# Edge attention of a graph network: two tiles of edges at a time, gathered in order of relation

**Profile.** The page is one execution under the profiler, slowest core; times in us unless marked ns, Lnnn a source line. Parts: engine busy times, 40 slices in busy tenths (PEclk is TensorE's granted clock), DMA queues, the critical chain, the costliest instruction groups (busy, mean ns, idle before and its releaser), DMA issues. The chain is left out here.

```text
span 1704.5 us, 37188 instructions
## 1 busy us (share of the span) xinstructions
PE 1381.2 (81%) x9583; PEld 1255.1 (74%) x9584; DVE 1263.1 (74%) x5535; ACT 717.6 (42%) x2064; POOL 975.6 (57%) x1030
## 2 busy tenths in 40 slices
PE   1098989897739999999999999999007898888885
PEld 1088888897739999999999998998006777777774
DVE  4377777786526666666679999688884888888886
ACT  0056666665411111111111111111004999999998
POOL 3465555554146555555555556551004989989997
PEclk9999999999969999999999999999557999999998
DMA  5489999999722212111221222121007888988983
GB/s 99 121 252 283 278 281 278 274 288 229 163 73 66 60 48 59 58 56 52 58 59 49 62 59 59 51 59 35 1 1 184 222 224 226 232 231 219 230 230 103
DMA packets 270137, 239.21 MB, mean 140 GB/s; under 512 B 49751, under 2 KB 206761, under 8 KB 270065
## 3 DMA queue, kind: packets, MB, share of 16 engines
q1 hardware_dynamic: 174890, 132.70, 29.2%
q10 hardware_dynamic: 75719, 65.86, 12.7%
q0 software_dynamic: 19456, 39.82, 9.6%
HBM read 159.20 MB, written 78.94 MB: 140 GB/s over the span
## 5 line engine op out<-in xcount | busy, mean ns | idle before, releaser
L1396 DVE SCALAR_TENSOR_TENSOR ae_xt<-ae_typ_b,ae_ps_t 128x256 f32<-128x256 f32 x980 | 389.7, 415 | 147.4 <-PE ae_ps_qkv L1298 146.0
L1298 PE MATMUL ae_ps_qkv<-w_qkv,ae_xt 128*128 128x256 f32 x1960 | 457.0, 380 | 0.0
L1298 PEld LDWEIGHTS ae_ps_qkv<-w_qkv,ae_xt 128*128 128x128 f32 x1960 | 358.6, 191 | 40.9
L1348 ACT ACTIVATE ae_q<-ae_ps_qkv,zero_c 128x128 f32<-128x128 f32 x196 | 72.0, 368 | 598.0 <-PE ae_ps_qkv L1298 598.0
L1270 POOL DMA_INDIRECT ae_rows<-x_d,ae_idx x196 | 185.3, 945 | 230.9 <-DVE ae_idx L1391 222.8
L1295 PE MATMUL ae_ps_qkv<-w_qkv,ae_xt 128*128 128x128 f32 x1960 | 252.0, 276 | 0.0
L843 POOL DMA_INDIRECT n_rows<-in_x,n_idx x196 | 187.7, 957 | 84.5 <-issue 46.2
L1295 PEld LDWEIGHTS ae_ps_qkv<-w_qkv,ae_xt 128*128 128x128 f32 x1960 | 235.5, 193 | 0.1
L1273 POOL DMA_INDIRECT ae_rows<-x_d,ae_idx x196 | 190.7, 973 | 64.7 <-issue 58.5
L1987 POOL TENSOR_TENSOR n_xbeta<-n_xg,bet_b 128x512 f32<-128x512 f32 x98 | 124.5, 1270 | 124.6 <-DMA n_xg<-x_d 124.6
L872 PE MATMUL n_ps_t<-ident,n_xg 128*128 128x128 f32 x784 | 112.0, 287 | 98.0 <-DVE n_onehot L742 97.5
(11 more groups left out here) (193 smaller groups left out, 2399.3 us busy)
## 6 DMA issues: line engine op xcount, KB each, us to landing
n_win<-rows_d SPq DMA_DIRECT2D x392, 65.0 KB
n_win<-att_d SPq DMA_DIRECT2D x392, 65.0 KB
n_xg<-in_x ACTq DMA_DIRECT2D x48, 512.0 KB
x_d<-n_yg ACTq DMA_DIRECT2D x48, 512.0 KB
n_xg<-x_d SPq DMA_DIRECT2D x48, 512.0 KB
out_x<-n_yg SPq DMA_DIRECT2D x48, 512.0 KB
rows_d<-n_rows ACTq DMA_DIRECT2D x49, 260.0 KB, 4.5
ae_typ_b<-typ_d SPq DMA_DIRECT2D x28, 448.0 KB
```

What stands on the lines that cost most here:

```text
L1298: last = nc.tensor.matmul(ps_qkv[u][:, 1:3, :], xt[:, u, r, 0, :], m.w_qkv[:, r, 1:3, :], start=(r == 0), stop=(r == R - 1))
L1396: last = nc.vector.scalar_tensor_tensor(xt[:, u, r, :, :], typ_b[:, j % TURN, None, :].broadcast_to([P, 2, P]), float(r), ps_t[u][:], ALU. ...
```

**Old kernel.**

- median of 3 runs: 1707.51 us (1706.76 to 1707.8)
- the profiled execution, its time: 1706.24 us
- its span in the trace: 1704.5 us
- PE (TensorE matmul) busy: 1381.2 us, 81%
- DVE (VectorE) busy: 1263.1 us, 74%
- ACT (ScalarE) busy: 717.6 us, 42%
- POOL (GpSimd) busy: 975.6 us, 57%

**Reference program.**

```python
for r in range(R):                       # R = 5, x: [50000, 128]
    mask = edge_types == r
    q = jnp.einsum('eh,khd->ekd', x_dst, W_Q[r])
    k = jnp.einsum('eh,khd->ekd', x_src, W_K[r])
    v = jnp.einsum('eh,khd->ekd', x_src, W_V[r])
    logits = (q * k).sum(-1) / scale + attn_bias[r][None, :]
    # softmax over the edges of one target and relation -> attn
    out = out + jax.ops.segment_sum(attn[:, :, None] * v, dst, num_segments=n)
```

**Modification.** Edges are handled in 98 pairs of tiles, 256 edges. `setup` now counts, for each pair, where each relation begins, gives every edge its slot in the order of relation, stores slots and sorted types as bf16, and lays the bias out for all edges as the first value of the logits. In `attend_edges` a one-hot product puts the indices of a pair in order (split in a high and a low part), so the rows are gathered sorted. Each relation is masked and projected only in a stretch `LO[r]:HI[r]` of 128 to 130 columns; the weights are now the stationary side, so the results come out transposed. q times k is summed by head in a product with `by_head`. A last one-hot product, `back`, restores the order of edges for v and logits. If a relation begins outside its stretch, the kernel's general branch is taken. The first part is 84 tiles, the second 112.

```diff
+LO = [max(0, math.floor(GE * r / R - SPREAD[r])) for r in range(R)]
+HI = [min(GE, math.ceil(GE * (r + 1) / R + SPREAD[r + 1])) for r in range(R)]
+    if r < R - 1:
+        HI[r] = max(HI[r], LO[r] + P)
...
 # setup, VectorE
+            for r in range(1, R):
+                last = nc.vector.tensor_scalar(typ_rows[:, r - 1, :], typ_gf, float(r), None, ALU.is_lt)
+            link(last)
+            link(nc.vector.tensor_reduce(starts_g[:], typ_rows, AX.X, ALU.add))
...
+            for r in range(R):
+                one = m.of_type[:, :, r:r + 1].broadcast_to([P, NT, H])
+                bias = bias_in[:, r, None, :].broadcast_to([P, NT, H])
+                if r == 0:
+                    link(nc.vector.tensor_tensor(bias_e[:, 0], one, bias, ALU.mult))
+                else:
+                    link(nc.vector.tensor_tensor(bias_e[:, 1], one, bias, ALU.mult))
+                    link(nc.vector.tensor_tensor(m.logit[:] if r == R - 1 else bias_e[:, 0], bias_e[:, 0], bias_e[:, 1], ALU.add))
...
 # attend_edges, TensorE
-                for r in range(R):
-                    nc.tensor.matmul(ps_qkv[u][:, 0, :], xt[:, u, r, 1, :], m.w_qkv[:, r, 0, :],
-                                     start=(r == 0), stop=(r == R - 1))
-                for r in range(R):
-                    last = nc.tensor.matmul(ps_qkv[u][:, 1:3, :], xt[:, u, r, 0, :], m.w_qkv[:, r, 1:3, :],
-                                            start=(r == 0), stop=(r == R - 1))
+            def place(i, j):
...
+                for b in range(2):
+                    for a in range(2):
+                        last = nc.tensor.matmul(ps_i[:, b, :, :], into[:, u, a, b * P:(b + 1) * P],
+                                                m.edge_hl[:, bass.ds(g * 2 + a, 1), :, :], start=(a == 0), stop=(a == 1))
...
+            def project(i, j, ahead=None):
...
+                pe.wait_ge(masked, done(g))
+                pe.wait_ge(prod_ok, done(g - 1))
+                for k, side in ((0, 1), (1, 0)):
+                    for r in range(R):
+                        last = nc.tensor.matmul(ps_qk[:, k, LO[r]:HI[r]], m.w_qkv[:, r, k, :],
+                                                xt[:, u, side, AT[r]:AT[r + 1]],
...
+                pe.wait_ge(v_ok, done(g - 1))
...
+                for r in range(R):
+                    last = nc.tensor.matmul(ps_v[:, LO[r]:HI[r]], m.w_qkv[:, r, 2, :], xt[:, u, 0, AT[r]:AT[r + 1]],
+                                            start=(r == 0), stop=(r == R - 1), skip_group_check=True)
...
+            def undo(i, j):
...
+                for a in range(2):
+                    for b in range(2):
+                        last = nc.tensor.matmul(ps_out[:, a, :], back[:, u, b, a * P:(a + 1) * P], vl[:, b, :],
+                                                start=(b == 0), stop=(b == 1))
...
+            def finish(i, j):
...
+                for b in range(2):
+                    of = slice(b * P, (b + 1) * P)
+                    nc.tensor.transpose(ps_vl[:, b, 0:F], vt[:, of], m.ident[:])
+                    last = nc.tensor.matmul(ps_vl[:, b, F:F + P], prod[:, of], m.by_head[:], start=True, stop=True)
...
+            def step(i, j, first=False, left=None):
+
+                if left is None or left > 2:
+                    turn(i, j + 2)
+                project(i, j, (i, j + AHEAD_IDX) if left is None or left > AHEAD_IDX else None)
+                if not first:
+                    undo(*(i, j - 1) if j else (i - 1, GTURN - 1))
+                finish(i, j)
...
 # attend_edges, VectorE (step runs these for one pair)
+                    add_bias(*(i, j - 2) if j >= 2 else (i - 1, j - 2 + GTURN))
+                if left is None or left > 1:
+                    mask(i, j + 1)
+                gather_back(i, j)
+                dot(i, j)
+                if left is None or left > AHEAD_IDX + 1:
+                    spread(i, j + AHEAD_IDX + 1)
+                if left is None or left > AHEAD_IDX:
+                    rank(i, j + AHEAD_IDX)
```

More of the change, by code:

```diff
@@ L22 @@
+import math
 import concourse.bass as bass
@@ L76 @@
 REACH = 5
-CUT = NT // TURN // 2 * TURN
+GE = 2 * P
+EDGE_GROUPS = NT // 2
+GTURN = 14
+GHALF = GTURN // 2
+AHEAD_IDX = 5
+CUT = 3 * GTURN * 2
+SPREAD = [5 * (GE * (r / R) * (1 - r / R)) ** 0.5 for r in range(R + 1)]
+LO = [max(0, math.floor(GE * r / R - SPREAD[r])) for r in range(R)]
[4 more added lines that the diff above has]
+    else:
+        LO[r] = min(LO[r], GE - P)
+AT = [sum(HI[k] - LO[k] for k in range(r)) for r in range(R + 1)]
+ROUND_UP = float(1 << 23)
 FAR = [(8, 63), (64, 511), (512, 4095), (4096, EP)]
@@ L81, with fill_step @@
 NPROBE = NEAR + len(FAR) + 1
[L85 to L90, removed]
+FILL = (["equal"] * REACH + ["apart"] + ["line"] * 2 + ["top"] + ["gap"] * 3 + ["max"] * (4 * REACH) + ["less"]
+        + ["gap"] * 4 + ["total"] + ["sum"] * (4 * REACH) + ["invert"] * 4 + ["attn"])
+SOFTMAX_AT = CUT // 2 + 1
+def fill_step(k):
+    return SOFTMAX_AT + 2 * k // 3
+LINES_AT = CUT // 2 + 3
+NEIGHBOURS_AT = fill_step(FILL.index("top")) + 1
+RAISE_AT = fill_step(FILL.index("less")) + 1
+ATTEND_AT = fill_step(len(FILL)) + 2
+BACK_AT = ATTEND_AT - 1
 assert LEAD > max(2 * SHIFTS, TB - 2, WSLOTS - 1, TURN // 2)
@@ L496, in _ @@
             nc.vector.tensor_scalar(m.bias_r[:], bias_in[:], SCALE, None, ALU.mult)
-            nc.vector.tensor_copy(m.bias_1[:], bias_in[:])
+            for r in range(1, R):
+                last = nc.vector.tensor_scalar(typ_rows[:, r - 1, :], typ_gf, float(r), None, ALU.is_lt)
+            link(last)
+            link(nc.vector.tensor_reduce(starts_g[:], typ_rows, AX.X, ALU.add))
+            for r in range(1, R):
+                row, to = m.local_id[0:HALF, 0:GE], sorted_b[:] if r == R - 1 else sorted_r[:, r % 2, :]
+                if r == 1:
+                    link(nc.vector.tensor_scalar(to, row, starts_g[:, 0:1], None, ALU.is_ge))
+                else:
+                    last = nc.vector.scalar_tensor_tensor(to, row, starts_g[:, r - 1:r], sorted_r[:, (r - 1) % 2, :],
+                                                          ALU.is_ge, ALU.add)
+                    link(last) if r < R - 1 else last.then_inc(sorted_ok, 1)
@@ L1215, in attend_edges @@
[L1215 to L1222, removed]
+        rows = sb("ae_rows", [P, GHALF, 2, 2, F])
+        idx = sb("ae_idx", [P, GHALF, 2, 2], I32)
@@ new lines, in attend_edges @@
+        low = sb("ae_low", [P, 2, 2, 2])
+        types = sb("ae_types", [P, 2, GHALF, GE], BF16)
+        slots = sb("ae_slots", [P, 2, GHALF, GE], BF16)
+        into = sb("ae_into", [P, 2, 2, GE], BF16)
+        back = sb("ae_back", [P, 2, 2, GE])
+        xt = sb("ae_xt", [P, 2, 2, AT[R]])
+        qt = sb("ae_qt", [P, GE])
+        vt = sb("ae_vt", [P, GE])
+        prod = sb("ae_prod", [P, GE])
+        vl = sb("ae_vl", [P, 2, F + H])
+        ps_t = [pb(f"ae_ps_t{i}", [P, 2, GE]) for i in range(2)]
@@ new lines, in attend_edges @@
+        ps_qk = pb("ae_ps_qk", [P, 2, GE])
+        ps_vi = pb("ae_ps_vi", [P, 2 * GE])
+        ps_v, ps_i = ps_vi[:, 0:GE], ps_vi[:, GE:GE + 8].rearrange("p (b i k) -> p b i k", b=2, i=2)
+        ps_vl = pb("ae_ps_vl", [P, 2, GE])
+        ps_out = pb("ae_ps_out", [P, 2, F + H])
+        landed = [sem(f"ae_landed{i}") for i in range(GHALF)]
+        types_in = [sem(f"ae_types_in{i}") for i in range(2)]
+        slots_in = [sem(f"ae_slots_in{i}") for i in range(2)]
+        into_ok, placed, low_ok, idx_ok = sem("ae_into_ok"), sem("ae_placed"), sem("ae_low_ok"), sem("ae_idx_ok")
@@ L1226, in attend_edges @@
         apart = sb("ae_apart", [lines, REACH, wide])
[L1227 to L1231, removed]
+        line = prob = sb("ae_line", [lines, H, wide])
+        part = sb("ae_part", [lines, H, P])
+        top = total = sb("ae_top", [lines, H, P])
+        attn = sb("ae_attn", [P, NT - CUT, H])
         ps_line = [pb(f"ae_ps_line{i}", [P, 4, P]) for i in range(2)]
@@ L1269, in _ @@
                     pool.nop(nofuse=True)
[L1270 to L1275, removed]
+                    for b in range(2):
+                        for side in range(2):
+                            nc.gpsimd.indirect_dma_start(
+                                rows[:, s, side, b, :], None, m.x1_d,
+                                bass.IndirectOffsetOnAxis(idx[:, s, b, side:side + 1], axis=0)).then_inc(landed[s], 16)
@@ new lines, in place @@
+            def place(i, j):
+                g, u = i * GTURN + j, j % 2
+                pe.wait_ge(into_ok, done(g))
+                pe.wait_ge(idx_ok, done(g - 1))
+                for b in range(2):
+                    for a in range(2):
+                        last = nc.tensor.matmul(ps_i[:, b, :, :], into[:, u, a, b * P:(b + 1) * P],
+                                                m.edge_hl[:, bass.ds(g * 2 + a, 1), :, :], start=(a == 0), stop=(a == 1))
+                last.then_inc(placed, 1)
@@ new lines, in turn @@
+            def turn(i, j):
```

(198 more changed lines are left out.)

311 lines of the change are left out of this document (199 added, 112 removed).

**Estimate beforehand.** The prediction took TensorE to bound the edge stage and VectorE's chain the setup. From 1707.5 us it took 78 for the edge stage, added 33 for the setup and 8 for the stage's ends: 1670 us, range 1637 to 1705.

**Outcome.** Faster: a run takes 5.9% less time than it did.

The changed kernel takes 1607.39 us (median, 1604.2 to 1615.32) beside 1707.65 us of the kernel before on the same chip: a ratio of 0.941, 95% interval 0.939 to 0.944.

A forecast was written before the change was run, and what follows sets the result against it.

The forecast's parts named there:

- the price of a record: Edge stage, TensorE: 0.128 us per 128-column record and 0.233 per 256-column one before; about 0.12 for each new projection record.
- the new pair: Edge stage: two tiles after the change take TensorE 6.2 us, 0.8 us less for each of 98 pairs, or 78 us.
- row transposes: Edge stage, TensorE: the four row transposes of a pair stay, at 0.6 us.
- head sums and their transposes: Edge stage, TensorE: two new transposes and two head sums add 0.8 us a pair.
- restoring: Edge stage, TensorE: four new products that restore the order of edges add 1.0 us a pair.
- index sums: Edge stage, TensorE: four small new products that build the indices add 0.25 us a pair.
- The old pair: Edge stage of the kernel before: 45.8 tiles in 160 us, so two tiles take 7.0 us.
- the way to 1733 us: Edge stage rival: handover waits of about 0.4 us per step of a pair leave some 15 us saved; slower had chance 0.11.
- The setup: Setup: ranks, sorted types and bias add about 33 us to VectorE's chain, all on the path.
- the longer way to the first rows: Start of the edge stage: the longer way to the first gathered rows costs about 4 us.
- the larger last product: End of the edge stage: the last part grows from 98 to 112 tiles, its 13.2 us product by 1.9 us.
- the drain: End of the edge stage: the drain grows by 2 us.

**Why the prediction was wrong.**

**The main cause of the outcome.** The change makes TensorE's work on two tiles of edges 5.57 us instead of 7.0, because the twenty records in which 256 columns stream, at 0.216 us each, are gone: there are thirty of 128 to 130 columns at 0.111 us, in place of twenty of 128 at 0.112 and twenty of 256 at 0.216. (A record is what TensorE's timeline shows; an f32 product leaves two.) Projections fall from 6.56 to 3.43 us a pair; the new products take back about 1.7 us. Over 98 pairs that is 139 us, and the edge stage became 133.8 us shorter, as its first projection comes 8.3 us later. With 256 columns streamed again in the projections alone, the pair took 8.70 us and the kernel 1926.9 us, beside 1716.53 us of the kernel before.

**The step that failed: the price of a record.** The prediction put the new pair at 6.2 us, and so the saving at 78 us. It took prices from the busy time of a group divided by its records (0.128 us for 128 columns), put the projections at 0.12 a record and gave the other products estimates of the same kind. But a group's busy time runs to the modelled end of its last record, over the start of the next group: ten records of 128 columns are listed as 1.28 us, while the next group starts after 1.12. The real terms, by starts: projections 3.43 against 3.6, row transposes 0.44 against 0.6, head sums and their transposes 0.66 against 0.8, restoring 0.93 against 1.0, index sums 0.11 against 0.25. Together these are 0.68 us, or 0.63 against the 6.2 us to which the sum of 6.25 was rounded: 62 us over 98 pairs, which is the miss. The old pair, at 7.0 us, was taken from the elapsed time and was right, so only one side of the difference was too dear. The trace of before showed it: at 0.128 and 0.233 us a record the twenty records of one tile's projections add up to 3.61 us, and the whole tile takes 3.50.

TensorE's busy share doesn't show the gain either: it is 160 of 160 us at 7.0 us a pair and at 5.57. The Trainium skill, in "Perfetto Trace Analysis", section "Identifying the Most-Contended Engine", says that the busy share of matmuls is not a good measure of how close TensorE is to its roofline (the most that it can do), and names the share of weight loads, beside the arithmetic done, in its place. The traces agree on the first part. The loads went from 91% (146.17 of 160 us) to 99.8% (159.66 of 160 us), but at 91% too TensorE's records followed one another without a pause.

**What holds TensorE now** the prediction did not ask: it took all work as streamed columns. With only 64 columns streaming, records still started 0.112 us apart; with 64 streaming and 64 stationary, 0.058; with 128 streaming and 64 stationary, 0.109; with 256 streaming and 128 stationary, 0.216. So a record costs the larger of its two sides, and with 128 f32 columns on each the load is slightly the longer one. The Trainium skill, in "TensorE: Matmul & The Clock Gate", section "LDWEIGHTS (loading the stationary operand)", has the load take its columns divided by 1.2, in ns. By that, as an estimate, 128 columns take 107 ns and 64 take 53; the traces are near both, at 112 and 58 ns. For the forecast this made no difference, as the stretches are 128 wide at least; for the next step it does: leaving them at 84 to 130 columns, not widened, changed the edge stage by 3.6 of 570 us.

**Handovers between engines.** The prediction held that the waits are short enough to keep TensorE full, and named 0.4 us of waits a pair as the way to 1733 us. Right: TensorE was busy 160 of 160 us at its full clock, and stayed so while VectorE, with the softmax mixed in, was busy 39.21 of 40 us. There is not much room: with TensorE's projections shortened to 64 columns on both sides, it waited for gathered rows, which GpSimd starts 1.25 us apart, 5.0 us a pair.

**The setup.** Predicted: 33 us of new passes in VectorE's chain, all on the path. Measured: 31.9 us at its end, 29.4 us where the edge stage starts. The new passes take 34.0 us, so their size was right, but not all of it is on the path: 6.3 us fall into a wait for GpSimd that the kernel before had. Against that the chain starts 4.3 us later, which the prediction did not have. That the sum came out is in part luck. With the nine passes for the bias replaced by a fill, the setup ended 14.8 us earlier, so these are on the path; the kernel took 1597.26 us, about 10 us less.

**The ends of the stage.** Predicted 4 us for the longer way to the first rows, 1.9 for the larger last product and 2 for the drain. The first projection starts 20.6 us into the stage instead of 12.3 (514.74 to 535.36, and 485.36 to 497.66), so 8.3 us, twice the estimate; the last product grew by 1.9 us, as said. The 2 us of drain don't show: beyond the 139 us of the pairs and the 8.3 us of its start, the stage is 3 us shorter, not longer. 8.3 and 1.9 less these 3 are about 7 us against 8 predicted; the errors cancel, which is luck.

**What to carry to other kernels.**

Price TensorE's work by the distance between the starts of groups in its timeline, not by a group's busy time over its count: in short groups the tail of each is counted on top. A product whose streamed side is cut from 256 to 128 columns costs about half; below 128 nothing more comes, as long as 128 f32 columns have to be loaded for it. What is left then is to cut the count of products, which was not tried here. Where a change adds chained passes to a setup, look first for a wait that they can fall into: here 6.3 of 34.0 us did, and the rest was paid at the setup's end.

**What the runs showed of the hardware that was not expected.**

- An f32 product with 128 stationary columns, which is two records, takes 0.112 us a record with 64 columns streaming, and no more with 128.
- Halving the stationary columns alone made the pair longer, 6.0 instead of 5.57 us, with pauses of 0.17 us in the loads where products of 64 and of 128 stationary columns follow one another.
- The sums for the indices, bf16 with 4 columns streaming and 128 stationary, start about 0.027 us apart, four in 0.11 us, where f32 records with as many stationary columns are 0.112 us apart. But the f32 record behind them holds TensorE 0.08 us longer than the others, so the four cost 0.19 us in all.
- The clock granted to TensorE was 0.50 in the 20 us ahead of the first projection, in which it was busy for 3.7 us, and rose at different points: over the next 10 us it was 0.86 on average in the kernel after, and 0.50 with 64 columns streaming, where the first pair then took 9.3 us instead of 6.4.
